# Decoder layer: quantisation scales and one-hot indices prepared first, scale split by PSUM sums, halves of the score maxima on GpSimd

**Profiler page.** One profiled execution on the slowest core, in us unless ns is written; L12 is line 12 of the kernel. 1 busy time (PEld: TensorE's weight loads), 2 busy tenths in 40 slices (PEclk: granted clock), 3 DMA queues, 4 the chain that ended last, 5 costly groups with the idle time before them and its releaser, 6 DMA issues.

```text
span 315.1 us, 4153 instructions
## 1 busy us (share of the span) xinstructions
PE 216.0 (69%) x1360; PEld 122.9 (39%) x1372; DVE 204.4 (65%) x463; ACT 163.3 (52%) x263; POOL 104.9 (33%) x118
## 2 busy tenths in 40 slices
PE   0010675352868877785756895989888869999992
PEld 0010554200313232332322462656574335888640
DVE  0899777999987877888668555255256663433233
ACT  1379956690568765885263564586742502333200
POOL 1139999263145432440101132144332110222200
PEclk9999999655699999999769598999999996999999
DMA  6970284865000000000000000000000000000000
GB/s 210 376 286 0 88 309 113 127 150 62 0 4 0 1 0 3 0 2 3 1 0 1 0 2 1 3 0 2 0 1 2 0 34 2 33 2 0 3 33 33
DMA packets 7717, 14.90 MB, mean 47 GB/s; under 512 B 1680, under 2 KB 4656, under 8 KB 7184
## 3 DMA queue, kind: packets, MB, share of 16 engines
q1 hardware_dynamic: 7440, 14.37, 15.5%
q10 hardware_dynamic: 256, 0.26, 0.3%
HBM read 12.20 MB, written 2.36 MB: 46 GB/s over the span
## 4 chain that ended last, share of the span: by engine, by line
PE 41%; DVE 28%; ACT 13%; issue 9%; DMA 4%; POOL 2%; SPq 1%; DVEq 0%; POOLq 0%; ACTq 0%
PE dve_bank L773 17%; DVE mrow L1271 5%; PE dve_bank L796 5%; DMA region_a<-woT 4%; PE pv_bank L709 4%; PE pv_bank L796 3%; DVE region_a L1291 3%; PE dve_bank L640 2%; DVE mhalf L1279 2%; DVE mhalf L1278 2%; PE st_bank L685 2%; DVE stats L1088 2%; POOL rstd L1020 1%; PE dve_bank L733 1%; PE act_bank L754 1%
## 5 line engine op out<-in xcount | busy, mean ns | idle before, releaser
L773 PE MATMUL dve_bank<-tern,w_gu 128*128 128x256 f16 (+1 forms) x528 | 61.3, 277 | 2.3 <-DVEq L1373 1.7
L773 PEld LDWEIGHTS dve_bank<-tern,w_gu 128*128 128x128 f16 (+1 forms) x528 | 52.9, 102 | 11.7 <-DVEq L1373 2.5
L1271 DVE TENSOR_REDUCE mrow<-dve_bank 128x2 f32<-128x512 f32 x64 | 43.0, 687 | 12.8 <-PE dve_bank L640 10.6
L935 ACT ACTIVATE probs<-st_bank 128x1024 f32<-128x1024 f32 x32 | 32.7, 1023 | 29.1 <-PE st_bank L695 29.1
L1008 POOL TENSOR_TENSOR w_gu<-region_a,w_gu 128x512 f16<-128x512 f32 (+1 forms) x24 | 25.4, 1057 | 50.2 <-ACT w_gu L840 50.1
L640 PE MATMUL dve_bank<-qk_stack 128*128 128x256 f16 x128 | 27.9, 312 | 20.6 <-DVE mrow L1271 16.3
L1020 POOL TENSOR_TENSOR rstd<-mv,small 128x1 f32<-128x1 f32 x16 | 9.3, 579 | 83.6 <-DVE mv L1091 83.1
L568 PE MATMUL act_bank<-ident,tmp 128*128 128x128 bf16 x48 | 6.1, 268 | 36.9 <-DVE tmp L1179 25.6
L1369 DVE SCALAR_TENSOR_TENSOR trig<-trig,dve_bank 128x256 f32<-128x256 f32 (+1 forms) x22 | 9.3, 421 | 33.6 <-ACT trig L980 33.4
L1291 DVE TENSOR_TENSOR region_a<-nib,st_bank 128x512 f32<-128x512 bf16 (+2 forms) x35 | 22.5, 643 | 8.8 <-ACT nib L915 5.8
L640 PEld LDWEIGHTS dve_bank<-qk_stack 128*128 128x128 f16 x128 | 10.5, 104 | 39.6 <-DVE mrow L1271 25.3
(11 more groups left out here) (179 smaller groups left out, 414.6 us busy)
## 6 DMA issues: line engine op xcount, KB each, us to landing
w_gu<-ctx SPq DMA_DIRECT2D x2, 1024.0 KB, 12.1
region_a<-wT SPq DMA_DIRECT2D x1, 1536.0 KB, 9.9
qk_stack<-qk_scratch SPq DMA_DIRECT2D x8, 192.0 KB, 5.5
state<-x SPq DMA_DIRECT2D x2, 512.0 KB, 7.0
region_a<-woT SPq DMA_DIRECT2D x1, 1024.0 KB, 12.7
qk_stack<-qk_scratch SPq DMA_DIRECT2D x16, 64.0 KB, 2.2
out<-state SPq DMA_DIRECT2D x4, 256.0 KB, 2.0
packed_down<-qd SPq DMA_DIRECT2D x1, 768.0 KB, 7.7
```

The costliest lines, as they stand in the source:

```text
L773: last = pe.matmul(dve_bank[k][0:w, m * S:(m + 1) * S], lhs, rhs[:, c, tokens], start=(c == 0 and n == 0), stop=(c == DC - 1 and n == 2))
L935: act.activation(probs[:, n % 2, part * 4 * S:(part + 1) * 4 * S], st_bank[:, 2 * a:2 * a + 2, :].rearrange("p a n -> p (a n)"), ACT.Exp). ...
L1271: dve.tensor_reduce(mrow[:, q, 0, 2 * pair:2 * pair + 2], dve_bank[k][:, :].rearrange("p (e k) -> p e k", e=2), AX.X, ALU.max).then_inc(ba ...
```

**Starting point.**

| what | value |
| --- | --- |
| time, median of 3 runs | 317.21 us (317.05 to 317.98) |
| profiled execution: its own time / span | 316.93 us / 315.1 us |
| TensorE busy (matmul / weight load) | 216.0 us / 122.9 us |
| VectorE busy | 204.4 us |
| ScalarE busy | 163.3 us |
| GpSimd busy | 104.9 us |
| chain of waits, share by engine | PE 41%, DVE 28%, ACT 13%, issue 9%, DMA 4% |
| read from / written to HBM | 12.20 MB / 2.36 MB |

**Computes.**

```python
def _act_quant(x):                       # 8 bit, one scale for each row
    scale = 127 / clip(max(abs(x), axis=-1), 1e-05)
    return clip(round(x * scale), -128, 127) / scale
def _weight_quant(w):                    # ternary, one scale for each matrix
    scale = 1.0 / clip(mean(abs(w)), 1e-05)
    return clip(round(w * scale), -1, 1) / scale
def _bitlinear(x, w): return einsum('...i,oi->...o', _act_quant(x), _weight_quant(w))

# attention: 32 query heads, 8 key and value heads, 16 wide
normed = _layernorm(x, ln_w, ln_b)
q, k, v = [_bitlinear(normed, W) for W in (Wq, Wk, Wv)]
q, k = _rope(q), _rope(k)
attn = softmax(q @ k.T * 16 ** -0.5)
x = _layernorm(x + _bitlinear(attn @ v, Wo))

# context: fake_quant rounds to 0..255 with a scale and a zero point
x = _layernorm(x + fake_quant(x) @ fake_quant(ctx))      # ctx 2 x 512 x 512

# feed-forward: 512 -> 1376 -> 512, groups of 128 rows share scales s and zeros z
def _dequant(qweight, scales, qzeros, g_idx):
    return (w4 - (z4 + 1)[g_idx]) * scales[g_idx]
h = silu(x @ Wg) * (x @ Wu)
x = _layernorm(x + h @ Wd)
```

**Change tried.**

- The scales, their largest value, and the powers of two derived from it come first: the scales are loaded ahead of x into the place of the packed gate weights, and the zero points and one-hot indices are prepared at the start. The trig table moves from ScalarE's queue to SyncE's.
- The split of the scales into three bfloat16 parts is done by TensorE: a matmul with a diagonal of powers scales the rows into PSUM, matmuls with minus identity subtract the parts already taken, and ScalarE copies each part out.
- The two halves of the maxima are made by GpSimd instead of VectorE, from a maxima buffer that is doubled.
- Two instead of ten context operations stand ahead of the projections. The v projections and one-hot transposes move from between the projections to between the first maxima.
- The second batch's restack from DRAM is issued in the first two slots of the exponentials, and the unpacking no longer waits for the second batch's writes.
- The maxima's lead is 7 slots instead of 6, and other positions in the plan are renumbered.

The diff, without declarations of semaphores and most context:

```diff
--- before
+++ after
...
@@ -67,20 +68,23 @@
 SLOTS = B * SETS * PAIRS
-MAX_LEAD = 6
-SPLIT_END_AT = 6
+MAX_LEAD = 7
+CTX_FIRST = 2
 CTX_REST_AT = 4
-UNPACK_UP = (11, 13)
-UNPACK_GATE = (0, 3)
-GU_SLOTS = 17
-
-POST_FIRST = 2
-POST_END = 8
-DOWN_FIRST = 7
-FFN_FIRST = 8
+BETWEEN_AT = 0
+BETWEEN_STEP = 2
+RESTACK = 0
+UNPACK_UP = (5, 12)
+UNPACK_GATE = (0, 4)
+GU_SLOTS = 21
+
+POST_FIRST = 1
+POST_END = 9
+DOWN_FIRST = 5
+FFN_FIRST = 10
 FFN_EARLY = 8
-FILL = (2, 1, 1, 3, 0, 1, 0, 1, 1, 2)
+FILL = (2, 1, 1, 3, 0, 1, 0, 1, 1, 1)
 DOWN_EARLY = 1
@@ -93,21 +97,19 @@
     ctx = [("ctx_op", (b, part, k)) for b in range(B) for part in range(2) for k in range(4)]
-    plan = [("const", 0), ("wsum", 0), ("ln1_stats", 0), ("ln1", 0), ("xqT", 0), ("xqT", 1), ("ln1_stats", 1),
-            ("wscale", 0), ("ln1", 1)] + ctx[:3] + [("xqT", 2)] + ctx[3:4] + [("xqT", 3)] + ctx[4:10] + \
-           [("weights", 0), ("rowscale", 0), ("rowscale", 1), ("indices", 0)]
-    ctx = ctx[10:]
-    between = [("v", t) for t in range(TILES)] + [("onehots", n) for n in range(3)]
+    plan = [("const", 0), ("index", 0), ("ints", 0), ("idents", 0), ("scale_power", 0), ("ln1_stats", 0), ("scale_power", 1),
+            ("ln1_a", 0), ("scale_power", 2), ("wsum", 0), ("split", 0), ("ln1_b", 0), ("onehotT", (0, 4)), ("xqT", 0), ("xqT", 1),
+            ("ln1_stats", 1), ("wscale", 0), ("split", 1), ("onehotT", (4, 19)), ("ln1_a", 1), ("ln1_b", 1), ("clear", 0)] + ctx[:CTX_FIRST] + \
+           [("split", 2), ("xqT", 2), ("xqT", 3), ("weights", 0), ("rowscale", 0), ("rowscale", 1)]
+    ctx = ctx[CTX_FIRST:]
+    between = [("onehots", n) for n in range(3)] + [("v", t) for t in range(TILES)]
     for b in range(B):
         for c in (QKC - 1, *range(QKC - 1)):
-            plan += [("qk", (b, c))] + between[:1]
-            between = between[1:]
-            if (b, c) in ((1, QKC - 4), (1, QKC - 3), (1, QKC - 2)):
-                plan += [("scale_power", c - (QKC - 4))] + ctx[:1]
-                ctx = ctx[1:]
+            plan += [("qk", (b, c))] + ctx[:1]
+            ctx = ctx[1:]
+            if b == 0 and c in (0, QKC - 2):
+                plan += [("restack", (0, int(c > 0)))]
     plan += [("qk_end", 0)]
-    plan += [("split", 0)] + ctx[:2] + [("ints", 0)]
-    ctx = ctx[2:]
@@ -124,6 +126,8 @@
     extra = {z: [] for z in range(SLOTS + 1)}
+    for g in range(2):
+        extra[RESTACK + g].append(("restack", (1, g)))
     for z, step in spread([("unpack", (0, c)) for c in range(DC)], *UNPACK_GATE):
@@ -142,11 +146,14 @@
         plan += [step]
-        if n == SPLIT_END_AT:
-            plan += [("split_end", 0)]
-        elif n == CTX_REST_AT:
-            plan += ctx
+        if n >= BETWEEN_AT and n % BETWEEN_STEP == 0:
+            plan += between[:1]
+            between = between[1:]
+        if n >= CTX_REST_AT:
+            plan += ctx[:1]
+            ctx = ctx[1:]
         plan += [step for at, step in unpack_up if at == n]
+    plan += between + ctx
     for z in range(SLOTS):
@@ -212,9 +219,6 @@
         wo_raw = region_a[:, DC * WALL:DC * (WALL + D)].rearrange("p (c n) -> p c n", c=DC)
-        s_f32 = region_a[:, 0:INTER]
-        s_rest = region_a[:, INTER:2 * INTER]
-        s_part = region_a[:, 2 * INTER:2 * INTER + INTER // 2].bitcast(BF16)
         h_high, h_low = (region_a[:, n * FC * S // 2:(n + 1) * FC * S // 2].bitcast(FP16).rearrange("p (j t) -> p j t", j=FC)
@@ -248,6 +252,9 @@
         packed = [w_gu[:, m, DC - 1, :].bitcast(I32) for m in range(2)]
+        take_off = w_gu[:, 1, DC - 1, 0:96].bitcast(BF16).rearrange("p (a r) -> p a r", a=2)
+        power_diag = w_gu[:, 1, DC - 1, 96:192]
+        s_f32 = w_gu[:, 0, DC - 1, :]
         packed_down = sb("packed_down", [P, 3, D], I32)
@@ -333,6 +340,7 @@
         dve_bank = [stack.enter_context(nc.psum_tensor(f"dve_bank{i}", [P, 512], F32)) for i in range(2)]
+        scale_sum = st_bank[:, :, :].rearrange("p a n -> p (a n)")[:, 0:INTER]
         pv_bank = stack.enter_context(nc.psum_tensor("pv_bank", [P, 512], F32))
...
@@ -395,8 +403,10 @@
                 n += 1
-        ffn_items, n = {}, 0
+        ffn_items, max_items, n = {}, {}, 0
         for kind, i in plan:
+            if kind == "max":
+                max_items[i] = n
             if kind == "ffn":
@@ -488,19 +498,24 @@
             xt = x.rearrange("b (u p) d -> p (b u) d", p=P)
+            sp.dma_start(ident[:, :], cst[:, 0:P]).then_inc(in_cst, 16)
+            sp.dma_start(s_f32[0:96, :], sc_all).then_inc(in_sc, 16)
             sp.dma_start(state[:, 0:TPB, :], xt[:, 0:TPB, :]).then_inc(in_x[0], 16)
...
             sp.dma_start(gb[:, 1, :], ln_b.partition_broadcast(P)).then_inc(in_gb, 16)
-            sp.dma_start(ident[:, :], cst[:, 0:P]).then_inc(in_cst, 16)
             sp.dma_start(w_raw, wT).then_inc(in_w, 16)
...
             sp.dma_start(shift[:, :], shifts).then_inc(in_s, 16)
-            sp.dma_start(gix[:, :], gidx).then_inc(in_s, 16)
-            sp.dma_start(is_gu, cst[:, 4 * P + 2 * S:4 * P + 2 * S + 2]).then_inc(in_s, 16)
-            sp.dma_start(zq[96:P, :], zq_all).then_inc(in_sc, 16)
-            sp.dma_start(rowcode[:, :, :], cst[:, P + 2 * S:4 * P + 2 * S]).then_inc(in_s, 16)
+            for b in range(B):
+                sp.dma_start(ctx_raw[:, b, :, :], ctx[:, b, :, :]).then_inc(in_ctx[b], 16)
+            for j in range(SET):
+                sp.dma_start(trig[j::SET, :, :].rearrange("d a t -> d (a t)"), cst[0:DH, P:P + 2 * S]).then_inc(in_trig, 16)
+            sp.wait_ge(s_summed, 3)
+            sp.dma_start(packed[0], qg).then_inc(in_q, 16)
+            sp.dma_start(packed[1], qu).then_inc(in_q, 16)
+            sp.dma_start(packed_down[:, :, :], qd).then_inc(in_qd, 16)
             halves = 0
@@ -509,8 +524,10 @@
                     sp.dma_start(scratch[b, c].rearrange("a p t -> p a t"), qk_halves[b][:, c, :, :]).then_inc(scratch_ready[b][part], 16)
+                if kind == "restack":
+                    b, g = i
                     rows = [(r, qk_stack[DH * r:DH * (r + 1), b, :, :]) for r in range(4)]
-                    if c == 0:
+                    if g == 0:
                         sp.wait_ge(scratch_ready[b][0], 16)
@@ -519,20 +536,11 @@
                                          scratch[b, 0, r // 2].rearrange("(d j) t -> d (j t)", d=DH)).then_inc(stack_ready[b][0], 16)
-                    if c == QKC - 2:
+                    if g == 1:
                         sp.wait_ge(scratch_ready[b][2], 16 * (QKC - 2))
...
                                          scratch[b, 1:QKC - 1, r // 2].rearrange("c (d j) t -> d c (j t)", d=DH)).then_inc(stack_ready[b][1], 16)
-                if kind == "weights":
-                    for b in range(B):
-                        sp.dma_start(ctx_raw[:, b, :, :], ctx[:, b, :, :]).then_inc(in_ctx[b], 16)
-                if kind == "rowscale" and i == B - 1:
-                    sp.wait_ge(w_ready, 2)
-                    sp.dma_start(s_f32[0:96, :], sc_all).then_inc(in_sc, 16)
-                    sp.dma_start(packed[0], qg).then_inc(in_q, 16)
-                    sp.dma_start(packed[1], qu).then_inc(in_q, 16)
-                    sp.dma_start(packed_down[:, :, :], qd).then_inc(in_qd, 16)
                 if kind == "maxT":
@@ -611,6 +619,17 @@
                               start=True, stop=True).then_inc(bank_full, 1)
+                if kind == "split":
+                    pe.wait_ge(power_ready, 1)
+                    if i > 0:
+                        pe.wait_ge(s_split, i)
+                    for n0, nn in PIECES:
+                        last = pe.matmul(scale_sum[0:96, n0:n0 + nn], power_diag[0:96, :], s_f32[0:96, n0:n0 + nn],
+                                         start=True, stop=(i == 0))
+                        for n in range(i):
+                            last = pe.matmul(scale_sum[0:96, n0:n0 + nn], take_off[0:32 * n + 32, n, :],
+                                             s_rows[0:32 * n + 32, n0:n0 + nn], start=False, stop=(n == i - 1))
+                    last.then_inc(s_summed, 1)
                 if kind == "ctx_sum":
@@ -619,7 +638,7 @@
                 if kind == "onehots":
-                    pe.wait_ge(onehotT_ready, 1)
+                    pe.wait_ge(onehotT_ready, i + 1)
                     n0, n1 = 8 * i, min(19, 8 * i + 8)
@@ -657,7 +676,7 @@
                             pe.wait_ge(abank_done, taken["onehots", 2, 2])
-                            pe.wait_ge(srows_ready, 1)
+                            pe.wait_ge(s_split, 3)
                             pe.wait_ge(z_ready, 1)
@@ -839,8 +858,10 @@
-            for j in range(SET):
-                act.dma_start(trig[j::SET, :, :].rearrange("d a t -> d (a t)"), cst[0:DH, P:P + 2 * S]).then_inc(in_trig, 16)
+            act.dma_start(zq[96:P, :], zq_all).then_inc(in_zq, 16)
+            act.dma_start(gix[:, :], gidx).then_inc(in_gix, 16)
+            act.dma_start(rowcode[:, :, :], cst[:, P + 2 * S:4 * P + 2 * S]).then_inc(in_gix, 16)
```

(118 more changed lines are left out.)

**Estimate beforehand.** The prediction took VectorE to set the pace where the change acts, and TensorE in the last stage. Its terms, -8 - 4 + 2.5 and 1 us back, sum to -8.5, so 308.5 us, range 300 to 315.

**After the run.** Run time went down by 4.0%.

The kernel after takes 304.76 us (median of 4, 303.59 to 305.21) against 317.14 us before: ratio 0.960, interval 0.957 to 0.962. The profiled execution took 303.59 us, its span 301.8 us. TensorE's mean granted clock does not explain the difference: it was 0.911 in the profiled execution before, and of the four executions after, the one with the lowest, 0.873, still took 305.09 us.

What follows compares the result with a forecast made beforehand.

Steps and rivals of the forecast that it cites:

- the likeliest case: Whole kernel: the summed terms, -8.5 us, giving 308.5 us; chance of being faster 0.84.
- VectorE sets the pace until the first batch's attention ends: Where the change acts: VectorE busy 26.17 of 27 us (62 to 89 us), then 46.34 of 56 (89 to 145 us).
- The halves of the maxima, taken off VectorE, give 8 of their 13.3 us: Maxima: 32 halvings, 13.3 us, leave VectorE; 8 us gained, later waits for TensorE and ScalarE take the rest back.
- A small operation costs GpSimd 0.58 us: Maxima's halves on GpSimd: about 0.58 us each, some 19 us in all, with nobody expected to wait for it.
- The preparation of scales and zero points, moved ahead of the projections, gives 4 us: Between projections and first maxima: some 5 us of steps move into the wait for weights, 0 to 17 us; 4 us gained.
- The front, with the scales' loads and VectorE's first steps, costs 2.5 us: Kernel's start: scale loads, about 1.8 us, and scale steps before the first normalisation, overlapping in part, cost 2.5 us.
- The reordered later units cost 1 us: Feed-forward units: their new order gives 1 us back.
- The other side, a first normalisation 5 us late and transposed maxima held back by GpSimd: Front and maxima: normalisation slips 5 us, late small GpSimd operations delay every set; 320 us, chance of being slower 0.10.

**Why the prediction was right in direction and short in size.**

The main cause of the 4.0% (317.1 to 304.8 us) is that the stages from the projections to the end of the first batch's attention got 19.6 us shorter, while they begin 8.2 us later: 11.4 of the 13.3 us between the two traces. No single part of the change carries this; three steps, measured one on top of the other and each uncertain by some 2 us, make it up. Halves of the maxima on GpSimd alone took 0.75% off the kernel before, about 2.4 us. Moving the preparation (scales, zero points, one-hots, v, split, restack) under the old plan numbers took off another 1.4%, about 4.5 us. The new plan numbers took off the last 1.9%, about 6 us; 2.6 us (by the times) to 3.5 us (by the ratios) of them came from spreading the gather units over 21 slots instead of 17, set alone, and none that could be told from the longer lead, set alone. The middle step hides two large ones: without the split's second and third pass the kernel took 297.81 us, so those passes give back about 6 us, and the rest of the move gains about 10, if the two simply add: the passes were taken out under the new plan numbers, and the rest was not tried alone.

The prediction was 308.5 us with 300 to 315; the time lies inside, and 4 us below the likeliest case (the prediction's terms, taken from 317.2 us, give 308.7). Step by step:

- *VectorE sets the pace until the first batch's attention ends.* The traces bear this out ahead of the first exponential, where VectorE was busy 17.90 of 18.45 us from the first maximum to the first exponential. In the first batch's attention it was busy 48.26 of 57.61 us, and once the halves were off it (41.88 of 53.37 us) TensorE was the busier, 45.04 us.
- *The halves of the maxima, taken off VectorE, give 8 of their 13.3 us.* This failed in size. They gave 2.4 us alone and about 3.2 us as the last part added. The first batch's attention did get 4.2 us shorter, when they were moved alone, but 1 us went ahead of it, where GpSimd made its part of the split and the zero points first, took up the first halves at 70.81 us and the second at 75.37 us, and kept TensorE idle for 8.5 us, and 1.3 us in the second batch's exponentials. The 13.3 us were also misread: 8.0 us of them was no work but waiting while a GpSimd operation ran. A half started at 65.06 us lasted 2.73 us, to the end of GpSimd's subtraction, against 0.17 us elsewhere. The Trainium skill, in "SBUF — State Buffer", section "SBUF: two separate sides", describes the port pair that GpSimd shares with some of VectorE's operations, those with two inputs in SBUF among them, as an exclusive lock: whichever starts first holds it through the whole instruction, and the other waits. The rows agree: the halves have two inputs in SBUF, and the nine long ones, 0.28 to 2.73 us, started behind a GpSimd operation and ended with it.
- *A small operation costs GpSimd 0.58 us.* The price was taken from the power that GpSimd computes for a normalisation; the cast and the subtraction that make the halves took 0.26 and 0.25 us.
- *The preparation of scales and zero points, moved ahead of the projections, gives 4 us.* Too small. The projections fell from 23.44 to 14.34 us. 5.2 us of it is work taken off VectorE, near the 5 us estimated. The other 3.9 us is idle time, which the prediction did not count: TensorE had stood between two projections on v matmuls and one-hot transposes, several of which waited 0.2 to 1.3 us for ScalarE to empty their one bank, and VectorE waited 5.1 us in all for projections. After, it waited 1.1 us.
- *The front, with the scales' loads and VectorE's first steps, costs 2.5 us.* About right for what was priced, and a term was left out. The weights' scaling began 1.7 us later. But the first projection was taken up 8.2 us later, because the prediction gave no term to the split itself: nine float32 matmuls, each in two records of 1.01 us, and nine bfloat16 ones of 0.61 us. The last pass stands on TensorE ahead of the transposes and row scales that VectorE waits for. VectorE idled 6.10 us there. With the two later passes taken out, the first projection was taken up at 40.70 us, not 46.88, which is 2.0 us later than before, and the kernel was about 6 us faster. The missing term of these two passes is some 6 us.
- *The reordered later units cost 1 us.* Wrong in sign: the plan numbers gave about 6 us. Spreading the gathers took TensorE from 45.33 to 42.98 us in the first batch's attention, ScalarE from 40.43 to 37.35, and the units fell into the second batch's stretch, which did not grow. The prediction priced only a loss from the new order, and not the work that the numbers take out of the first batch's attention.
- *The other side, a first normalisation 5 us late and transposed maxima held back by GpSimd.* As a loss for the kernel neither came: the weights' scaling slipped 1.7 us, and the first batch's attention, in which GpSimd makes the halves between the weight halves, shrank. TensorE did wait 4.9 us for GpSimd's halves in the second batch's exponentials, but with the halves put back on VectorE it waited 4.7 us there. The hold-up that was feared, 8.5 us, is seen where the halves were moved alone, with the split still on GpSimd.

In sum, the halves gave 2.4 us where 8 were counted, the move of the preparation with the front 4.5 where 1.5 were counted, and the plan numbers 6 where a loss of 1 was counted. Two errors against the change were larger than the one in its favour, so the sum came out 4 us short. That the time still lies inside the range is in part luck: errors of 6, 3 and 7 us stand behind a miss of 4, and the move's own 3 is what is left of an unpriced cost of 6 and a larger unpriced gain.

What stays open: of the plan numbers' 6 us, about 2.5 us or more is not accounted for by the gathers or the lead. Most of it lies in the second batch's exponentials, 87.5 us with the old numbers and 85.0 us after, in which the first feed-forward unit is taken up at 174.25 and 183.53 us; that feed-forward units held up the maxima there is argued, not tried, and the lead of seven slots alone brought that stretch to 85.8 us with the first unit at 176.98 us. The restack, the deferred context operations and the move of v and one-hots were not tried apart either; for the last, only the waits of the two traces speak.

**What to carry to other kernels.**

Do not take an engine's busy time in a stage for what taking the work off it gives (here 13.3 us of busy time gave 2.4 us): read how much of it is waiting for another engine, and which engine is next behind it in the same stretch. New work given to an engine "with room" costs nothing only if it doesn't stand in that engine's order ahead of something awaited; here matmuls on an engine with room to spare held up everything behind them and cost 6 us. Where stages overlap, moving units from the fuller stage to the one with waits can be worth more than taking work away: one number, 17 to 21 slots, gave 2.6 to 3.5 us.

**What was not expected of the hardware.**

In the kernel before, a VectorE operation on 8 numbers a row lasted 2.73 us, 16 times its usual 0.17 us, while a GpSimd subtraction of 96x1376 ran; the profile books it as VectorE's busy time. An int32 shift of 128x1376, 0.93 us elsewhere, lasted 3.02 us beside the next one. Not every VectorE operation is slowed: four reductions of the maxima, from 67.82 us on, kept their 0.69 us while GpSimd made the zero points. In the kernel after it goes the other way: a half that GpSimd started at 79.63 us, while VectorE unpacked from 79.54 to 80.42 us, lasted 0.84 us, to the end of the unpacking, against 0.20 us in the median.

The records of the split's float32 matmuls of 512 columns followed each other at 0.86 us, as the timeline of TensorE's weight loads in the kernel after shows:

```profile
15.05 0.28 PEld L627 LDWEIGHTS st_bank<-w_gu 96*96 96x96 f32 x1 [0.57 <-issue]
15.91 0.28 PEld L627 LDWEIGHTS st_bank<-w_gu 96*96 96x96 f32 x1 [0.57 <-issue]
16.76 0.28 PEld L627 LDWEIGHTS st_bank<-w_gu 96*96 96x96 f32 x1 [0.57 <-issue]
```

Each matmul has two such records, so it took 1.7 us at this pace. A bfloat16 matmul of 512 columns, with 128x128 weights, takes 0.22 us in the chain of waits of the same kernel, at the same granted clock (1.00 in both stretches):

```profile
187.65 0.22 PE st_bank L689
```

That is a ratio of 3.9 for one record and of 7.8 for a whole float32 matmul. The Trainium skill, in "FP8 and Floating Point Precision", section "TensorE Precision Notes", gives four passes through the array for true float32. One record comes near that factor, but the whole matmul cost about twice it; for these shapes the measured 1.7 us decides.
